# Other passes for nine side products of the first attention's last entry

**Trace summary.** The page is one execution under the profiler, slowest core; times in us unless marked ns, Lnnn a source line. Parts: engine busy times, 40 slices in busy tenths (PEclk is TensorE's granted clock), DMA queues, the critical chain, the costliest instruction groups (busy, mean ns, idle before and its releaser), DMA issues.

```text
span 1151.4 us, 18040 instructions
## 1 busy us (share of the span) xinstructions
PE 1025.2 (89%) x6589; PEld 850.0 (74%) x6589; DVE 775.2 (67%) x2207; ACT 623.6 (54%) x1200; POOL 272.2 (24%) x406
## 2 busy tenths in 40 slices
PE   6888988989886866588789999999999999999995
PEld 5455555546575866367679989998899889998895
DVE  5566776877547879746754676866776677666754
ACT  4465556663466454554553566546654566446640
POOL 3344363551120000001101212312132122321200
PEclk9598998988998898799989999999999999999998
DMA  7000010030300001011110101101011010010111
GB/s 228 20 1 19 3 37 2 21 105 26 89 8 3 1 1 37 1 73 46 47 43 14 37 1 38 37 1 37 1 37 38 1 38 32 6 37 1 38 38 36
DMA packets 29184, 36.88 MB, mean 32 GB/s; under 512 B 1732, under 2 KB 26536, under 8 KB 29096
## 3 DMA queue, kind: packets, MB, share of 16 engines
q1 hardware_dynamic: 24552, 31.02, 8.5%
q10 hardware_dynamic: 4544, 4.72, 1.3%
HBM read 31.40 MB, written 4.20 MB: 31 GB/s over the span
## 4 chain that ended last, share of the span: by engine, by line
PE 73%; DVE 17%; ACT 5%; issue 3%; POOL 2%; DMA 0%; SPq 0%; DVEq 0%; ACTq 0%; POOLq 0%
PE ps L1712 24%; PE ps L1695 23%; PE ps L828 3%; PE ps L781 3%; PE ps L805 3%; DVE ln_stats L86 3%; DVE ps L1040 3%; PE ps L1593 2%; PE ps L876 2%; PE ps L835 2%; PE ps L1668 2%; PE ps L1326 1%; PE ps L792 1%; PE ps L1556 1%; PE ps L844 1%
## 5 line engine op out<-in xcount | busy, mean ns | idle before, releaser
L1908 ACT ACTIVATE G<-ps,bias_col 128x512 f32<-128x512 f32 x192 | 134.6, 701 | 186.4 <-PE ps L1695 174.9
L1712 PE MATMUL ps<-w_h,G_h 128*128 128x256 f32 x768 | 217.2, 283 | 1.4 <-DVE rsum L2157 1.4
L1712 PE MATMUL ps<-w_h,G_l 128*128 128x256 f32 x768 | 216.8, 282 | 0.0
L1712 PE MATMUL ps<-w_l,G_h 128*128 128x256 f32 x768 | 216.7, 282 | 0.0
L2145 DVE TENSOR_TENSOR G_l<-G,G_h 128x512 fp32r<-128x512 f32 x192 | 154.4, 811 | 65.0 <-ACT G_h L1909 64.5
L656 ACT ACTIVATE probs<-ps 128x512 f32<-128x512 f32 (+3 forms) x256 | 98.3, 440 | 113.0 <-PE ps L792 112.7
L1695 PE MATMUL ps<-xT_h,w_h 128*128 128x512 f32 x384 | 155.1, 404 | 4.4 <-ACT G_h L1909 4.4
L1695 PE MATMUL ps<-xT_h,w_l 128*128 128x512 f32 x384 | 152.8, 398 | 0.0
L1695 PE MATMUL ps<-xT_l,w_h 128*128 128x512 f32 x384 | 152.7, 398 | 0.0
L1538 POOL TENSOR_TENSOR x_a<-xn,mlp_g 128x1024 f32<-128x1024 f32 x20 | 67.6, 3381 | 352.9 <-DVE xn L2182 352.9
L1040 DVE CUSTOM_DVE_ANT_0 ps<-ps,q_mask 128x128 f32<-128x128 f32 (+3 forms) x256 | 120.7, 512 | 43.8 <-PE ps L781 42.1
(11 more groups left out here) (269 smaller groups left out, 2030.2 us busy)
## 6 DMA issues: line engine op xcount, KB each, us to landing
w_raw<-L_ffn_W_T SPq DMA_DIRECT2D x12, 1024.0 KB, 5.0
hs<-L_attn_hidden_states SPq DMA_DIRECT2D x8, 512.0 KB, 4.1
x_kept<-hs SPq DMA_DIRECT2D x4, 512.0 KB, 3.4
w_raw<-x_kept SPq DMA_DIRECT2D x2, 1024.0 KB, 5.3
out<-xn SPq DMA_DIRECT2D x4, 512.0 KB, 2.9
w_raw<-L_ffn_ent_w_T SPq DMA_DIRECT2D x1, 1024.0 KB, 11.0
w_raw<-L_ffn_ent_pw SPq DMA_DIRECT2D x1, 1024.0 KB, 12.8
heads_T<-neg_rows SPq DMA_DIRECT2D x64, 2.0 KB
```

The lines of the kernel that those rows point to most:

```text
L1712: mm = pe.matmul(ps[:, 4 + t // 2, (t % 2) * D:(t % 2 + 1) * D], x[b % 2][f][:, t * P:(t + 1) * P], w2_chunk(w, f), start=(k == 0), stop=( ...
L1908: act.activation(G32[n % 4], bank, ACT.Gelu, bias=bias)
```

**Timings so far.**

| | us |
|---|---|
| median of 3 runs | 1154.33 |
| lowest and highest | 1154.02, 1156.3 |
| the profiled execution | 1153.17 |
| its span | 1151.4 |
| TensorE busy in it | 1025.2 (89%) |
| VectorE busy | 775.2 (67%) |
| ScalarE busy | 623.6 (54%) |
| GpSimd busy | 272.2 (24%) |

**Reference program.**

```python
for l in range(L):
    e = h @ ent_w[l] + ent_b[l]
    ent = e @ ent_pw[l] + ent_pb[l]
    h = _layer_norm(h + ent, ln3_g[l], ln3_b[l])
    t = jnp.einsum('bsd,pdf->pbsf', h, path_w[l]) + path_b[l][:, None, None, :]
    mod = jnp.cos(phase[l]) + jnp.sin(phase[l])
    interf = jnp.sum(t * mod[:, None, None, :], axis=0)
    h = _layer_norm(h + interf, ln4_g[l], ln4_b[l])
```

**Patch.** Only the table of the last entry's products is another. (In it the numbers are pair, pass, kind and argument.) The other pieces of pairs 2 to 7 stay where they are: att_T 0 and 1 in (2, 0) and (2, 2), out 0 and 1 in (3, 0) and (3, 3), next_T 0 and 1 in (6, 2) and (7, 1).

```diff
-LAST_AT = ((3, 1, "entangle", (0, 0)), (4, 0, "entangle", (0, 1)), (4, 1, "constant", 0),
-           (4, 2, "entangle", (1, 0)), (5, 0, "entangle", (1, 1)), (5, 1, "constant", 1),
-           (5, 3, "offset", 1), (6, 0, "offset", 3), (6, 1, "offset", 2))
+LAST_AT = ((2, 3, "entangle", (0, 0)), (3, 1, "entangle", (0, 1)), (4, 1, "constant", 0),
+           (4, 3, "entangle", (1, 0)), (5, 2, "entangle", (1, 1)), (6, 0, "constant", 1),
+           (6, 3, "offset", 1), (7, 0, "offset", 3), (7, 2, "offset", 2))
```

**Forecast.** TensorE was taken to bound pairs 3 to 6 and GpSimd the end of pair 7. The terms -3.2 + 1.2 + 0.7 + 3.0 = +1.7 us, and something for the clock, gave 1156.4 us, range 1152.6 to 1160.2.

**Effect.** Slower: a run takes 1.1% more time than it did.

| | before | changed |
|---|---|---|
| median of 4 runs, us | 1155.32 | 1169.94 |
| lowest and highest | 1154.02, 1158.99 | 1167.39, 1172.89 |
| the profiled execution | 1153.17 | 1172.89 |
| its span | 1151.4 | 1171.2 |

The changed kernel takes 1.0114 times as long, 95% interval 1.0087 to 1.014. It is slower by some 13 to 15 us. One run of the kernel with filled gaps took 1650.35 us at a mean granted clock of 0.554, where its other four took 1163.86 to 1165.93 us at 0.94, and is left out of the ratios.

A forecast was written before the change was run, and what follows sets the result against it.

The forecast's parts named there:

- a sum of 1.7 us: Whole change: -3.2 + 1.2 + 0.7 + 3.0 = +1.7 us, slower, before anything for the granted clock.
- GpSimd's wait in pair 7: Pair 7: keep must wait for offset 2, now in (7, 2), and starts 3 us later within the pass.
- a time within 0.2% of the kernel before: Whole kernel: chance 0.45, against 0.13 for faster and 0.42 for slower by over 0.2%.
- Pass (7, 2) starts about 2 us earlier: Pair 7: three offsets leaving save about 3.2 us, two returning give back 1.2, so this pass starts about 2 us earlier.
- The three terms ahead of that pass: Ahead of (7, 2): offsets leaving -3.2 us, two returning in (6, 3) and (7, 0) +1.2, ScalarE's wait in (5, 2) +0.7.
- Keep 3 us later within the pass.: Pass (7, 2): keep waits for scores and value product (1.4 us), offset (1.06) and its read (0.4): 3 us later.
- something: Longer TensorE idle time, in which the granted clock, 1.00 here, may fall: an unsized loss added to +1.7 us.
- Three offsets leave the full stretch, 3.2 us, and two give back 1.2 us.: Three offsets leaving save about 3.2 us; two, in (6, 3) and (7, 0), partly hidden behind exponentials, cost 1.2 us.
- TensorE's idle time in pair 7: Pair 7: TensorE has room, 4.38 of 6 us busy, and GpSimd sets the end.
- moves among full passes: Pairs 3 to 6, bound by TensorE: moving products among such passes moves their time and saves nothing.
- (5, 1) keeps VectorE's normalisation, and ScalarE in (5, 2) waits for a product of its own pass: 0.7 us: Passes (5, 1) and (5, 2): product gone but normalisation kept, ScalarE waits for its own pass's product; 0.7 us lost.

**Why the prediction was wrong.**

The prediction was 1156.4 us, 2.1 us over the median it started from: a sum of 1.7 us and some 0.4 us for the granted clock, without a working. Its range ended at 1160.2; the measured median is 1169.94 us, 14.6 us over the kernel before. So the size was some seven times too small. That the sum came out on the slow side, with GpSimd's wait in pair 7 as its largest loss, was right; a time within 0.2% of the kernel before had the highest chance.

**The main cause.** TensorE idles behind waits that were over in time before, and the granted clock falls behind them to its 1.2 GHz level. The wait that weighs most is that of keep, a bias addition of GpSimd that stands in pass (7, 0) of its order. It waits for the read of the last offset product, and the change puts that offset into (7, 2). With this wait moved back to the last constant product (and one for the last offset put ahead of the gate products in its place), the kernel takes 1158.97 us, 1.0017 times the kernel before (0.9996 to 1.0038), where the changed one takes 1.0114 to 1.0119 times. In two profiles, one of each of these kernels, that are alike up to (7, 3), the late keep costs 4.2 us to the first gate product and 2.6 us behind it; 2.1 of the 2.6 lie in the first twelve gate products, most of which run at the low clock. The other 3 to 4 us between the medians are not located by a profile.

**How much of the loss is keep's stays open.** By the medians it is 10 to 11 of some 14 us, by the two profiles 6.8 us. With keep early, the profile takes 6.1 us more than before from the scores of pass (2, 2) to the first gate product, but the median is only 2.7 us higher. And a kernel that spreads the entangle and constant products as the change does, but has all offsets done by (6, 3), so that keep does not wait, takes 1161.82 us, 1.0062 times (1.004 to 1.0084), though its profile is 1.1 us shorter there than that with the early keep. One profile per kernel does not settle this.

**"Pass (7, 2) starts about 2 us earlier": the step that failed.** The three terms ahead of that pass were -3.2, +1.2 and +0.7 us, so it should have started 1.3 us earlier. Counted from the scores of (2, 2), it starts 8.0 us later (64.6 us and 56.7 before). In a kernel whose clock is held at 1.00 by matmuls that nobody reads, put into TensorE's gaps, it starts 3.2 us later (59.9 us). So 4.7 of the 8.0 us are the clock's, which the sum did not count there. The other 3.2 us, against a forecast of -1.3, are waits and pieces at their new places; the matmuls added may cost some of them.

**"Keep 3 us later within the pass."** The mechanism was right, and so was the delay: keep starts 3.2 us after the scores of (7, 2), and from these scores to the first gate product the changed kernel takes 10.0 us and the kernel before 6.4, which is 3.5 us more. What was missed is the clock behind it: the prediction named a possible fall and gave it "something", without a working. The first twelve gate products took 2.89 us before, and 3.96 and 4.99 us in the two profiles of the changed kernel.

**The granted clock.** It was 1.00 in these passes before. In the changed kernel it fell to 0.50 four times between 302 and 339 us (three times in a second profile of it). Ahead of each fall TensorE had idled for 0.9 to 3.0 us at a time: behind a maximum in (5, 1), for ScalarE in (6, 0), for VectorE in (6, 3), for GpSimd in (7, 3). The length of one gap does not decide, since the kernel before has gaps of 1.11 us in (5, 3) and 1.82 us in front of its last value products with no fall behind them until about 350 us. With the unread matmuls in the gaps the clock stayed at 1.00 and the stretch from (2, 2) to the first gate product took 69.4 us, not 74.6, with every wait still in place: 5.2 us of the 11.5 lost there are the clock's, and the median fell by 4 us. The Trainium skill, TensorE: Matmul & The Clock Gate, "A second HAM failure mode: psum-queue depth-cycling", tells of a kernel in which frequent small idle times between groups of matmuls made the clock swing between its two levels, at a cost in throughput, while the median matmul ran at the full clock. This trace agrees with the swing and its cost; here the products inside a fall are themselves slow, a constant product with 5.3 us and not 3.7.

**"Three offsets leave the full stretch, 3.2 us, and two give back 1.2 us."** This failed in both halves. With the clock held at 1.00 the passes (5, 0) to (6, 2) take 16.7 us and not 17.8, so 1.1 us are won, net of ScalarE's wait below, where 3.2 less 0.7 were forecast; which bound takes over there was not shown. And (6, 2) to (7, 3) takes 9.8 us and not 6.4, so the three offsets cost 3.4 us there, their full 3 x 1.06 us and more, where 1.2 us were forecast for two of them and 1.06 for the third. TensorE's idle time in pair 7 was no room: the passes (6, 2) to (7, 2) are now five pieces in a row through one PSUM bank, and each waits until the last has been read, 1.70 us in (6, 3). In the changed kernel itself, with the clock's falls, the first part costs 2.1 us and the second 5.0.

**Left out: pass (2, 3).** The prediction took moves among full passes to be neutral. The first product now comes right behind a transposition through the same bank, and TensorE waits 2.40 us for VectorE to read it; before, the next pass's maximum and scores filled that time. To pass (4, 1), with the same work done, the changed kernel takes 1.7 us more. Neither this move nor the shared bank was tried alone, so their part is read from the waits and not shown.

**"(5, 1) keeps VectorE's normalisation, and ScalarE in (5, 2) waits for a product of its own pass: 0.7 us."** The wait is there: ScalarE idles 6.55 us and TensorE then 1.72 us, against 0.40 us at this place when the offsets alone are moved. What it costs alone was not tried.

The account of the stretch, changed against before: 1.7 us to (4, 1), 0.4 to (5, 0), 2.1 to (6, 2), 5.0 to (7, 3) and 2.4 to the first gate product, 11.5 us together. With keep's wait moved back and the gaps filled, 2.6 us are left.

**What to carry to other kernels.**

Before a piece of work is moved to a later place, look for every wait on its completion and ask where the waiter stands in its own engine's order: a wait that was long over can become the one that sets the end. Idle time of TensorE is room for a piece only if its buffer is free at that point; pieces that share one PSUM bank want passes without such a piece between them, not only passes with idle time. Price a new idle gap on TensorE with the granted clock as well as its own length, since here the falls cost 5.2 of the 11.5 us lost in the stretch where the change acts, nearly as much as the waits.

**What the runs showed of the hardware that was not expected.**

The granted clock fell behind idle times of TensorE of only 0.9 to 3.0 us, while gaps of 1.1 and 1.8 us in the kernel before had no fall behind them. It went on for 17 us at 0.50 in the kernel with the three offsets alone moved, with TensorE busy 15.65 of the 17.0 us, by the profile's modelled ends. The same program up to pass (2, 2) took 256.0 to 263.4 us in eight profiles. Differences of a few us between single profiles of this kernel are therefore read within a stretch, from one pass to another, and not from the spans.
